# Two heads on the two row halves of the array in a second attention, and a rotary embedding turned by copies

### Which function is being tuned?

```
x = x + layernorm(attention1(layernorm(x)))    # 8 heads of 64, rotary, causal, then Wo
x = x + layernorm(attention2(layernorm(x)))    # 8 heads of 16, no mask

attention1: q, k, v = y @ Wq.T, y @ Wk.T, y @ Wv.T
            q, k = rope(q), rope(k)            # rope: [x1*cos - x2*sin, x1*sin + x2*cos]
            softmax(q k.T / 8, causal) @ v, heads joined, @ Wo.T
attention2: yn = layernorm(y) * w + b; expert e of 4 takes tokens 256*e.. and the first 128 / 2**e features
            q, k, v = yn[:, :m] @ W[:, :m].T + bias
            softmax(q k.T * 128**-0.5) @ v, then o_w per expert, + o_b, + its own input
```

### Which lines change?

- The second attention's stack holds three terms (48 rows) for each head, and its marker and maximum rows come right behind them. The heads r and r + 2 of a group lie in the same columns, one from row 0 and the other from row 64. Scores and maxima are products over 48 to 50 rows at row 0 or row 64, issued so that the two halves alternate. The clears are gone.
- From the second step on (n > 0) the rotary projects once, 3 products of 512 columns in place of 12 of 256 for each of q and k. ScalarE copies the result from PSUM in four 32-row pieces, swapped; GpSimd multiplies the copy by the sines and adds it to VectorE's product with the cosines. Only the unswapped weights of the later pairs are split.
- The causal mask of the maxima uses the same tile as that of the scores; the mask tiles are rounded by ScalarE.
- Buffers move, and the scheduler's weights and order are new.

```diff
-TERMS = 4 * D2
+TERMS = 3 * D2
+PAIRED = (0, 2, 1, 3)
+UNITS2 = [("unit2", a, b, g, kb, h) for a, b, g in BLOCKS2 for kb in range(HT) for h in PAIRED]
+def turns(n, w):
+    return [("rot", n, w, k) for k in range(1 if n else 2)]
+def place_of(h):
+    return 64 * (h % 4 // 2), h // 4 * 2 + h % 2
...
-SLACK, RESERVED, STAY = 0.91, 0, 484.1
+SLACK, RESERVED, STAY = 1.4, 0, 448.3
...
# DMA queue, the stack of the second attention
                 for h in range(4):
                     rows = slice(2 * D2 * h, 2 * D2 * h + 2 * D2)
-                    for k in range(2):
-                        part = 1 if w == "q" else k
-                        sp.dma_start(dst[2 * D2 * k:2 * D2 * k + 2 * D2, 4 * g + h, :], src[rows, part, :])\
-                            .then_inc(stacked2[c, w, g], 16)
+                    row, at = place_of(4 * g + h)
+                    sp.dma_start(dst[row:row + 2 * D2, at, :], src[rows, int(w == "q"), :]).then_inc(stacked2[c, w, g], 16)
+                    once = slice(rows.start, rows.start + D2)
+                    sp.dma_start(dst[row + 2 * D2:row + TERMS, at, :], src[once, int(w == "k"), :])\
+                        .then_inc(stacked2[c, w, g], 16)
...
# TensorE, scores (unit2) and maxima (max2) of the second attention
-                mm(s[:, :], ks[b][:, 4 * g + h, kb * P:(kb + 1) * P], qs[a][:, 4 * g + h, :],
+                row, at = place_of(4 * g + h)
+                rows = slice(row, row + TERMS + b + 1)
+                mm(s[:, :], ks[b][rows, at, kb * P:(kb + 1) * P], qs[a][rows, at, :],
                    start=True, stop=True).then_inc(s_ready, 1)
...
-                    last = mm(m[:, :], qs[a][:, h, qb * P:(qb + 1) * P], ks[b][:, h, :], start=True, stop=True)
+                    row, at = place_of(h)
+                    rows = slice(row, row + TERMS)
+                    last = mm(m[:, :], qs[a][rows, at, qb * P:(qb + 1) * P], ks[b][rows, at, :], start=True, stop=True)
...
# TensorE, rotary
-                    for part in range(2):
+                    if n:
+                        for k3, (ws, y) in enumerate(((wqk_hi, y0t), (wqk_lo, y0t), (wqk_hi, y0lo))):
+                            last = mm(m[:, :], ws[:, p, "qk".index(w), 0, :], y[:, t0:t0 + HALF], start=(k3 == 0),
+                                      stop=(k3 == 2))
+                    for part in range(0 if n else 2):
...
# ScalarE, rotary
+                if k == "rot":
+                    r, part = ROT_AT[item], D1 // 2
+                    if r >= 2:
+                        act.wait_ge(rope_done, after("rope_done", ROTS[r - 2]))
+                    for d in range(0, P, part):
+                        e = d ^ part
+                        last = nc.scalar.copy(turned[d:d + part, r % 2, :], m[e:e + part, :])
+                    last.then_inc(evac_done, 1)
+                    return
...
# VectorE, rotary
+                    if n:
+                        dve.wait_ge(evac_done, after("evac_done", item))
+                        last = V.tensor_tensor(rtmp[:, r % 2].rearrange("p x t -> p (x t)"), m[:, :],
+                                               rope[:, 0, half(half_of(n))], ALU.mult)
...
# GpSimd, rotary
+                if n:
+                    swapped = turned[:, ROT_AT[item] % 2, :]
+                    add(swapped, swapped, rope[:, 1, half(half_of(n))], ALU.mult).then_inc(rope_done, 1)
+                    pool.wait_ge(rope_done, after("rope_done", item) - 1)
+                    add(rqk[:, k % 2, :], t.rearrange("p x t -> p (x t)"), swapped, ALU.add).then_inc(rope_done, 1)
+                    return
...
-            def clear(item):
...
-                x = (qs if w == "q" else ks)[c]
-                for h in range(H2):
-                    nc.gpsimd.memset(x[:, h].bitcast(F32), 0.0).then_inc(cleared, 1)
```

More of the change, by code:

```diff
@@ L81 @@
 BLOCKS2 = [(a, b, g) for a in range(2) for b in range(2) for g in range(GROUPS)]
-UNITS2 = [("unit2", a, b, g, kb, h) for a, b, g in BLOCKS2 for kb in range(HT) for h in range(4)]
+PAIRED = (0, 2, 1, 3)
+UNITS2 = [("unit2", a, b, g, kb, h) for a, b, g in BLOCKS2 for kb in range(HT) for h in PAIRED]
 UNITS = UNITS1 + UNITS2
@@ L135, in take_in @@
     return norm_of("x", c) + [("y0T", c)]
+def turns(n, w):
+    return [("rot", n, w, k) for k in range(1 if n else 2)]
 def rotated(n):
-    return [i for w in "kq" for i in [("rot", n, w, k) for k in range(2)] + [("split", n, w), ("stack", n, w)]]
+    return [i for w in "kq" for i in turns(n, w) + [("split", n, w), ("stack", n, w)]]
 def maxima1(n):
@@ L164, in maxima2 @@
 def maxima2(a, b, g):
-    return [("max2", a, b, h, qb) for h in range(4 * g, 4 * g + 4) for qb in range(HT)] + [("top2", a, b, g)]
+    return [("max2", a, b, 4 * g + h, qb) for r in range(2) for qb in range(HT) for h in (r, r + 2)] + [("top2", a, b, g)]
 def finish(c):
@@ L180 @@
 BLANKS = [("blank",), ("mark1", 0), ("mark1", 1)]
-CLEARS = [("clear", "q", 0), ("clear", "k", 0), ("clear", "k", 1), ("clear", "q", 1)]
-ALL = (HALVES + WSPLITS + [("masks",), ("consts",)] + BLANKS + CLEARS + [i for n in range(STEPS) for i in rotated(n) + maxima1(n) + divide(n)]
+MARKS2 = [("mark2", 0), ("mark2", 1)]
+ALL = (HALVES + WSPLITS + [("masks",), ("consts",)] + BLANKS + MARKS2 + [i for n in range(STEPS) for i in rotated(n) + maxima1(n) + divide(n)]
        + UNITS + PVS + OEVS + MAX2)
@@ L204 @@
     "y0T": (0.44, 0.49, 0.61), "wsplit": (0.52, 0.61), "V": (0.69, 0.49), "rot": (0.7, 0.61, 0.69),
[L205 to L209, removed]
+    "split": (0.53, 0.65), "stack": (2.75,), "unit2": (0.15, 0.49), "pv2": (0.9,), "sum1": (0.95,),
+    "recip": (1.72,), "scale": (0.61,), "oproj": (3.6,), "x1": (0.8,),
+    "xnT": (0.44, 0.68), "proj2": (0.9, 1.25, 0.65, 5.0), "v2p": (0.9, 0.61), "max2": (0.15, 0.6),
+    "top2": (0.22, 0.17, 1.0), "oev": (0.49,), "wts": (0.6, 0.2), "o2T": (0.44, 1.1), "aoT": (0.44, 0.49),
+    "resid": (1.6, 0.8), "fproj": (0.9, 0.47), "add": (0.65,), "store": (0.5,), "mark2": (2.0,), "masks": (0.5,),
     "consts": (1.3,), "blank": (1.8,), "mark1": (0.5,),
@@ L212 @@
 LATENCY = {"P": 0.31, "A": 0.25, "V": 0.2, "G": 0.2}
-LANDING = {"stack": 3.1, "top1": 1.8, "proj2": 1.8, "top2": 1.9, "clear": 2.0, "store": 2.3, "mark1": 2.3}
+LANDING = {"stack": 3.1, "top1": 1.8, "proj2": 1.8, "top2": 1.9, "mark2": 2.0, "store": 2.3, "mark1": 2.3}
 LANDED = {
-    (("stats", "x", 0), "V"): 4.9, (("stats", "x", 1), "V"): 7.9, (("y0T", 0), "P"): 6.0, (("wsplit", 0), "A"): 7.4,
-    (("wsplit", 1), "A"): 13.2, (("wsplit", 4), "A"): 13.9, (("masks",), "V"): 14.1, (("rot", 0, "k", 0), "V"): 11.2,
+    (("stats", "x", 0), "V"): 5.2, (("stats", "x", 1), "V"): 8.5, (("y0T", 0), "P"): 6.0, (("wsplit", 0), "A"): 7.8,
+    (("wsplit", 1), "A"): 13.6, (("wsplit", 4), "A"): 14.3, (("masks",), "A"): 15.0, (("rot", 0, "k", 0), "V"): 11.2,
     (("rot", PAIRS, "k", 0), "V"): 20.0, (("xnT", 0), "A"): 20.0,
@@ L221 @@
 SUM_ACT = 0.85
+PAIR_USE = 0.5
 def path_of(item):
@@ L234, in path_of @@
         return "AG"
-    if k == "clear":
-        return "GS" if item[1] == "k" else "G"
+    if k == "rot":
+        return "PAVG" if item[1] else "PVG"
     return PATH[k]
@@ L245, in time_of @@
     if k == "stats":
-        return 1.4 if engine == "V" else 2.3 if item[1] == "y" else 1.75
+        return 1.35 if engine == "V" else 3.0 if item[1] == "y" else 2.0
     if k == "wsplit" and item[1]:
-        return 0.49 if engine == "A" else 1.24
+        return (0.28 if engine == "A" else 0.68) if item[1] < PAIRS else 0.49 if engine == "A" else 1.24
+    if k == "rot" and item[1]:
+        return {"P": 0.67, "A": 1.95, "V": 0.61, "G": 2.5}[engine]
     if k == "norm":
-        return 0.8 if engine == "A" else 1.05
+        return 0.8 if engine == "A" else 1.4
     if k == "normp":
-        return 0.75
+        return 0.88
     if k == "o2T" and engine == "V":
-        return 1.8 if item[3] else 0.36
+        return 1.95 if item[3] else 0.4
     if k == "unit1":
@@ L258, in time_of @@
         own = sum(2 * (HALF - m0) / columns + MASK1 * (kb >= HT * half_of(item[1])) for kb, _, _, m0 in groups)
-        return {"P": own, "A": 0.06 + (c1 - c0) / 1200, "G": 0.95 if len(groups) == 2 else 1.24}[engine]
+        return {"P": own, "A": 0.06 + (c1 - c0) / 1200, "G": 1.25}[engine]
     if k == "pv1":
@@ L329, in needs @@
         if k == "split":
-            out["A"] += [(("rot", item[1], item[2], q), "G") for q in range(2)]
+            out["A"] += [(i, "G") for i in turns(item[1], item[2])]
         else:
@@ L334, in needs @@
             out["A"] += [(("consts",), "G"), (ROTS[-1], "G")]
-            out["S"].append((("clear", item[2], item[1]), "G"))
+            out["S"] += ([(UNITS[first_unit(PAIRS + item[1] + 1) - 1], "P")] if item[2] == "k"
+                         else [(i, "P") for i in [ROTS[-1]] + values(0) + values(1)])
         if s >= 2:
@@ L354, in needs @@
             if item[1] == 0:
-                out["P"].append((("masks",), "V"))
+                out["P"].append((("masks",), "A"))
```

(132 more changed lines are left out.)

14 lines of the change are left out of this document (removed), and 57 rows, old and new, of tables (PATH, PULL).

### Where does the old version spend its time?

How to read it: one execution, slowest core, us unless ns; L and a number is a source line. 1 busy time by engine, 2 the same in 40 slices (tenths; PEclk the granted TensorE clock), 3 DMA queues, 4 the chain that set the end, 5 groups by cost and what they waited for, 6 DMA issues and landing times.

```text
span 334.1 us, 6676 instructions; the slowest of 8 cores (330.8 to 334.1 us)
## 1 busy us (share of the span) xinstructions
PE 294.1 (88%) x1602; PEld 187.7 (56%) x1602; DVE 235.2 (70%) x426; ACT 155.9 (47%) x307; POOL 154.6 (46%) x219
## 2 busy tenths in 40 slices
PE   4639999989999999989899987888999999999950
PEld 4538887758686775755565462553444545454340
DVE  5474797768999689759466746957778879764153
ACT  2324333421353036353352355546576675776912
POOL 7774449547467779999979933100000000000014
PEclk9996999999999999999999999959999999999995
DMA  5936778440610072413200022043200000000002
GB/s 127 283 82 159 174 171 207 116 94 2 144 49 1 14 177 64 105 25 73 57 0 3 4 72 57 8 97 89 64 2 2 4 0 1 3 2 3 0 0 63
DMA packets 15259, 21.68 MB, mean 65 GB/s; under 512 B 3244, under 2 KB 6764, under 8 KB 15224
## 3 DMA queue, kind: packets, MB, share of 16 engines
q1 hardware_dynamic: 15224, 21.27, 26.6%
HBM read 3.81 MB, written 0.52 MB: 13 GB/s over the span
## 4 chain that ended last, share of the span: by engine, by line
PE 62%; DVE 9%; issue 8%; SPq 7%; POOL 6%; DMA 4%; ACT 3%; DVEq 0%; POOLq 0%; ACTq 0%
PE ring L966 9%; PE ring L1073 8%; PE attn L982 8%; SPq L850 6%; PE ring L1010 6%; PE attn L956 5%; PE ring L1022 5%; PE ring L936 4%; PE ring L937 3%; PE ring L1044 2%; DMA x<-x_dram 2%; PE ring L999 2%; PE ring L1055 2%; PE ring L1026 2%; POOL probs L1262 2%
## 5 line engine op out<-in xcount | busy, mean ns | idle before, releaser
L1132 ACT ACTIVATE probs<-ring 128x512 f32<-128x512 f32 (+1 forms) x208 | 107.6, 589 | 75.6 <-PE ring L966 26.5
L1513 DVE TENSOR_REDUCE mx<-ring 128x1 fp32r<-128x512 f32 x128 | 79.7, 682 | 29.1 <-PE ring L1073 28.9
L1262 POOL TENSOR_TENSOR probs<-probs 128x256 f32<-128x256 f32 (+2 forms) x64 | 58.2, 925 | 12.9 <-ACT probs L1132 9.6
L1301 POOL TENSOR_SCALAR var<-moments 128x4 f32<-128x4 f32 x10 | 2.3, 234 | 127.5 <-DVE moments L1397 127.1
L1458 DVE TENSOR_REDUCE mx<-ring 128x1 f32<-128x512 f32 x64 | 33.6, 579 | 6.2 <-PE ring L1022 6.1
L1280 POOL TENSOR_TENSOR rqk<-rtmp 128x256 f32<-128x256 f32 x32 | 26.0, 821 | 22.8 <-DVE rtmp L1435 20.6
L982 PE MATMUL attn<-probs,v 128*32 128x512 f32 x256 | 34.1, 604 | 2.3 <-ACT probs L1132 2.3
L956 PE MATMUL attn<-probs,v 128*64 128x512 f32 (+3 forms) x192 | 34.9, 495 | 0.0
L1473 DVE RECIPROCAL ot<-ring 128x256 f32<-128x256 f32 x16 | 27.3, 1735 | 7.5 <-PE ring L1037 7.4
L1435 DVE TENSOR_TENSOR rtmp<-ring,rope 128x512 f32<-128x512 f32 x32 | 21.8, 686 | 11.0 <-PE ring L1010 9.8
L936 PE MATMUL ring<-steps,k 128*128 128x512 f32 (+2 forms) x64 | 23.7, 370 | 0.1
(11 more groups left out here) (133 smaller groups left out, 545.9 us busy)
## 6 DMA issues: line engine op xcount, KB each, us to landing
steps<-hilo SPq DMA_DIRECT2D x24, 256.0 KB, 3.4
steps<-hilo SPq DMA_DIRECT2D x24, 128.0 KB, 3.4
k<-hilo SPq DMA_DIRECT2D x8, 256.0 KB, 3.8
steps<-hilo SPq DMA_DIRECT2D x32, 64.0 KB, 2.0
rope<-rope_in_dram SPq DMA_DIRECT2D x2, 512.0 KB, 8.9
k<-hilo SPq DMA_DIRECT2D x8, 128.0 KB, 3.4
k<-hilo SPq DMA_DIRECT2D x16, 64.0 KB, 2.0
qs<-hilo SPq DMA_DIRECT2D x16, 64.0 KB, 2.0
```

The costliest lines, as they stand in the source:

```text
L1132: nc.scalar.activation(probs[:, SLOT_OF[u], c0:c1], bank_of(item)[:, c0:c1], ACT.Exp, scale=SCALE1 if item[0] == "unit1" else SCALE2).then ...
L1262: add(a[:, q0:], a[:, q0:], probs[:, SLOT_OF[u], c0:c0 + HALF - q0], ALU.add).then_inc(sum_done, 1)
L1513: last = V.tensor_reduce(mx2[:, a, b, HT * h + qb:HT * h + qb + 1], m[:, :], AX_X, ALU.max)
```

### How long did it take before?

| | before |
|---|---|
| median of 3 runs | 337.06 us (335.41 to 337.07) |
| profiled execution, its own time | 336.91 us |
| span of its slowest core | 334.1 us |
| TensorE busy | 294.1 us, 88% |
| VectorE busy | 235.2 us, 70% |
| ScalarE busy | 155.9 us, 47% |
| GpSimd busy | 154.6 us, 46% |
| TensorE on the chain that ended last | 62% |
| granted TensorE clock, slowest core | 0.965 |

### What was expected?

TensorE was taken to bound both changed stages, at the full granted clock. With 15 us from the second attention and 7 from the rotary, 337 - 22 = 315 us, range 304 to 329 us.

### Faster or slower?

The edit cost 4.9% of the run time.

The kernel takes 353.56 us (median of 4 runs, 351.65 to 358.22) where the kernel before took 336.67 us beside it: 1.0489 times as long, with a 95% interval of 1.0433 to 1.0546. The forecast was 315 us. In some executions single cores, or the cores of a die, keep a lower clock for much longer and the time is some per cent longer: such an execution (358.22 us here) stays out of the ratio, the kernel before took 335.2 to 337.7 us in the others of its executions beside the experiments, and where every execution of a run has such cores, the least affected ones are compared.

A forecast was written before the change was run, and what follows sets the result against it.

The forecast's parts named there:

- TensorE bounds both stages: Both changed stages: TensorE sets the pace, busy 38.53 of 40 us in 120 to 160 us and 39.74 in 240 to 280.
- A paired product at 0.15 us: Second attention: a score or maximum product paired on row halves takes 0.15 us instead of 0.23, saving 20 us of TensorE.
- the value products' 0.13 us a piece: Second attention: 256 value products in 34.1 us, though one lasts 604 ns, taken to show that parts of the array overlap.
- its allowance for that: Second attention: weight loads and switching back to full-array work take some of the 29 us saving, leaving an estimated 20 us.
- a gain of 15: Second attention: 15 us counted at the end, out of 20 us saved on TensorE by pairing.
- Seven us from the rotary: First attention's rotary: 14 turns drop six 256-column products each, 10 us of TensorE, of which 7 reach the end.
- the longer chain: Rotary: ScalarE's copies, four for each turn, go into idle time but lengthen each turn's chain; no size in the sum.
- about even: First stage, GpSimd: losing 32 memsets of about half a microsecond offsets rotary work growing to twice 14 passes of 512.
- VectorE as the next limit, once the stage shrinks by 15%: Second attention: VectorE, with 6.16 us free in 240 to 280 us, sets the pace after about 15% shrinkage.
- The strongest way to the other side: Both stages: halves do not overlap, and over a microsecond of delay per rotary turn eats the 10 us: 343 us; slower 0.07.

### Why was the prediction wrong?

The forecast was 315 us and the kernel takes 353.6, 17 us more than before. The main cause is TensorE's clock in the second attention: the score and maxima products over 48 to 50 rows keep it at its lower level of 1.2 GHz for 51 us on the median core, against 7 us before. The same kernel with these products over all 128 rows, and none overlapping, takes 342.7 us: 11 of the 17 us go with the rows. The steps of the forecast, one by one:

**TensorE bounds both stages: right for what slows it, and not for what speeds it up.** It was busy for 39.74 of 40 us in the second attention before, and what slowed it there came out in the time. But less work for it did not shorten a stage. The first attention ended no earlier (see the rotary below). With pairs over 64 rows each, where seven of eight cores ran the last six blocks of the second attention at the full clock, TensorE was idle for 10.7 of 75 us, and these blocks took 79.8 us, 77.7 before.

**The clock was left out: this step failed, and it is the main cause.** The sum took 0.23 us a product and 0.15 a paired one, both at the full clock, as if the change could not touch it. In the new kernel 596 of the 2048 narrow products of the eight cores start at the lower level. It comes from the products' few rows: with the same order, the same waits and no overlap, the products over 48 to 50 rows made the kernel 379.6 us at best, over all 128 rows 342.7. In the first of these TensorE was busy for 25.00 of 25 us at a clock of 0.50, so idle time is not what held the clock down; and it stayed at 0.50 through 6 us of narrow products alone, which speaks against the changes between row counts as what holds it. In the kernel before, products of only 64 rows for the maxima alone took five of eight cores from 331 to 334 us up to 348 to 352, though the rows left out add nothing to the sums: by low stretches of 20 to 31 us (7 to 14 before) and by the changes between 64 and 128 rows together.

The clock first falls as before when TensorE waits between the two attentions (in the changed kernel from 205 to 208 us on every core, after waits of up to 1.9 us). With full rows the low stretches then add up to 14 to 21 us; with narrow pairs the first alone lasts 34 to 48. Seven of eight cores of the changed kernel fell again at 290 to 297 us, for 3 to 31 us, with no wait of over 0.5 us before it; with full rows none did there. The size fits half speed: with both halves filled to 64 rows the low stretch shrank by 17 us and the kernel by 10.

Two things stay open. Narrow products do not always mean the low clock: with the products over rows 0 to 50, seven of eight cores were back at the full clock at 284 to 292 us, and one then ran 65 us of the same work at it. And full-row products between the pairs did not bring it back: it stayed low for 27 to 102 us. By what measure the rows count is not shown.

The Trainium skill, "TensorE: Matmul & The Clock Gate", in its part on the clock gate, has a gate that is throttled by default and released by recent activity of the array. The trace agrees on the two levels and on the fall after TensorE's idle time; it differs where busy would be enough, since 25 us without a gap did not release it.

**A paired product at 0.15 us: mis-sized.** The halves do overlap; the two products of a pair start within 3 ns. But at the full clock only 976 of 1452 narrow products found a partner, for a partner needs a second free bank at the same moment. A pair then takes 337 ns to the next one (0.17 us a product), a product without a partner 280 ns, and 431 ns pass from a pair to a full-row or value product, where 327 passed from a single one. The 280 ns are a matter of this order, and not of the few rows: where all narrow products start at row 0 and none overlaps, they follow one another at 236 ns, as full ones did before (235). By these medians a product costs 0.226 us, against 0.251 before: over 256 of them 6 us and not 20. With the waits for banks it was 0.28 against 0.30, next to nothing. The forecast read the value products' 0.13 us a piece as proof for the halves; that shows that quarters overlap, but not what changing between the two ways costs, and its allowance for that had no row behind it. Where 64-row maxima alternated with full-row scores, 0.41 us passed from one to the other, 0.28 before. The Trainium skill, "TensorEngine Tiling (Array Packing)", section Key Properties, says that changing the tiling mode drains TensorE. The trace agrees: with a full-row product put ahead of each pair, 0.38 us passed from its 384 columns to the pair, where columns alone take some 0.17.

**The sum of both.** With both halves filled, so that less of the clock is lost, pairing gave 343.6 us, without any pairing 342.7: the overlap bought nothing net. Against the 342.7 the narrow pairs of the real change lose 11 us, where the forecast had a gain of 15.

**Seven us from the rotary: did not arrive.** TensorE's work did shrink, by the equal of 84 products of 256 columns, and its busy time in 20 to 60 us fell from 33.94 to 31.53. But the first attention's output projection ended at 196.8 us, 195.4 before (medians). The turn became a chain: four copies of 577 ns on ScalarE, which then worked 30.99 of those 40 us (12.89 before), and VectorE waited 7.3 us there for the copies. The forecast named the longer chain, but gave it no term in its sum. That the chain ate the gain is argued from these waits; no run shows it alone. On GpSimd the forecast was right: about even, 151.7 us against 154.6.

**VectorE as the next limit, once the stage shrinks by 15%: never reached.** VectorE waited for products longer than before (36.5 us against 28.9).

**What is left.** The run with full rows and no overlap has the second attention's products of before and still takes 6 us more than before. The six last blocks take 82.5 us there against 77.7, with TensorE busy for 49.71 of 50 us. That run has the new rotary and the new order of the work; the products follow one another at 295 ns on average instead of 275, though at the same median. The order, which puts both products of a pair side by side and makes them wait for two banks, fits that, but no run took it alone. With the rotary of before the scheduler made yet another order, and the kernel took 375 us or more, so the rotary's own share stays open.

The strongest way to the other side had been put at 343 us: halves that do not overlap, and a rotary chain that eats its gain. The halves did overlap. The rotary's gain did not arrive, as that way had it, but the time came out above 343 us through the clock, which neither way had.

### What carries over to other kernels?

Where TensorE is the limit and nearly always busy, ask of a change that narrows its products what it does to the granted clock, and read that row first; a product over fewer rows streams as many columns as a full one, and here such products kept the stage, the untouched products with it, at 1.2 GHz for tens of us once the clock had fallen. Count the changes between part-array and full-array products and the free banks that a pair needs, before taking half of a product's time as saved: six banks with two readers gave a partner to two products in three. And check that the time saved on TensorE is not spent waiting: at the full clock, pairs left it idle for 10.7 of 75 us and made the stage no shorter. Work that is moved to an idle engine is priced by its delay in the chain, and not by its sum.

### What did the runs show that was not expected?

- Products of 48 to 50 rows, none overlapping, kept the clock at 1.2 GHz for 75 us and more on every core, through a stretch in which TensorE was busy for 25.00 of 25 us; with the same products over 128 rows the low stretches summed to 14 to 21 us. Later in the same run the same kind of products ran at the full clock for over 60 us on six cores.
- Single cores of one program differ much under narrow products: in the run with rows 0 to 50 the low stretches after the first attention added up to 75 us on the best core and 140 us on the worst, and their spans were 363.8 and 391.5 us. That the narrow products make this spread is not shown: single executions of the kernel before have cores at 331 to 336 us and others at 347 to 348.
- A product over half of the rows costs what a full one costs, 236 ns to the next at the full clock, when its neighbours use the same rows; when they use the other half and it finds no partner, 280 ns. From a 64-row to a 128-row product 0.41 us pass on average, 0.28 between full ones.
- A full-row product of 384 columns between two pairs added 0.46 us: 0.80 us from pair to pair, 0.34 without it.
